# Normalising the attention outputs on VectorE from PSUM, with 32-column weighted sums and a new GpSimd order

### Which function is being tuned?

```python
h = layer_norm(x, ln1_g, ln1_b)
q, k, v = heads(h @ wq), heads(h @ wk), heads(h @ wv)       # 16 heads of 64, 512 tokens
sim = jnp.einsum('bihd,bjhd->bhij', q, k) * SCALE
attn = jax.nn.softmax(sim, axis=-1)
x = (jnp.einsum('bhij,bjhd->bihd', attn, v).reshape(b, n, H * DH) @ wo.T + bo) + x
x = cross_attention(layer_norm(x, ln2_g, ln2_b), context, wq2, wk2, wv2, wo2, bo2) + x
x = geglu_ffn(layer_norm(x, ln3_g, ln3_b), w_geglu, b_geglu, w_ffout, b_ffout) + x
```

### Which lines change?

ScalarE's copy (`sums_out`) and the buffer `Osb` go. VectorE itself multiplies the bank of the weighted sums with the spread inverses, right after `inverse_sums` of the same couple, in place of GpSimd; TensorE's next use of the bank waits for that product (`o_norm`) in place of the copy (`o_copied`). In `inverse_sums`, eight reciprocals on 32 partitions each become one on 128 partitions, which writes both halves of `Lc`, and, behind a wait for it, four on 32 partitions, which overwrite the halves that belong to another block of partitions. `weighted` issues four matmuls with 32 columns of V each instead of two with 64. On GpSimd, `zero_blocks` comes at place 20 instead of 22 and ahead of the tail's parts; the bias of the attention is added one half later, at place 17, for the other batch; and the low parts of the next layer's weights (with ScalarE's high parts) come in the couples that `NEXT_WEIGHTS` lists instead of one in each. The waits for added biases are renumbered to fit (`bias_nth`).

```diff
@@ GpSimd
             def tail(h):
...
                 bias_of(ln_nth(h, FF), b, ff_bias_row(h))
+                yield 17
+                pool.wait_ge(vec_loaded, 32 * max(2, layer_of(h - 1) + 2))
+                bias_of(ln_nth(h - 1, ATTN), batch_of(h - 1), rl[:, (layer_of(h - 1) + 1) % 2, 0, :])
                 if l + 1 < LOOP_LAYERS:
                     yield 20
                     rstd_of(ln_nth(h, ATTN), b)
-                    yield 21
+                    yield 22
                     hT_lo(h + B)
-                    yield 22
-                    pool.wait_ge(vec_loaded, 32 * max(2, l + 2))
-                    bias_of(ln_nth(h, ATTN), b, rl[:, (l + 1) % 2, 0, :])
...
             def zero_blocks(l):
-                yield 22
+                yield 20
...
-            def normalise(c):
-                pool.wait_ge(o_copied, c + 1)
-                pool.wait_ge(l_spread, c + 1)
-                if c >= PAIRS:
-                    pool.wait_ge(op_ready, nth(c // PAIRS - 1))
-                pool.tensor_tensor(On[:, c % PAIRS, :], Osb, spread[:, :], ALU.mult).then_inc(o_norm, 1)
...
-                fill = ahead if g == 0 else Filler(tail(g - 1), *([zero_blocks(l)] if b == 0 else []))
+                fill = ahead if g == 0 else Filler(*([zero_blocks(l)] if b == 0 else []), tail(g - 1))
...
                     key_sum(c, 1)
-                    if c >= 1:
-                        normalise(c - 1)
                     if c + 1 < COUPLES:
                         key_steps_lo(c + 1)
...
+        NEXT_WEIGHTS = ((), (0, 1, 2), (), (3, 4), (5,), (6, 7), (), ())
                     if b == 1 and l + 1 < LOOP_LAYERS:
-                        weights_lo(l + 1, i)
+                        for pair in NEXT_WEIGHTS[i]:
+                            weights_lo(l + 1, pair)
@@ ScalarE
-            def sums_out(c):
-                act.wait_ge(o_ready, c + 1)
-                if c >= 1:
-                    act.wait_ge(o_norm, c)
-                act.activation(Osb, ps[:, O_BANK, :], ACT.Copy).then_inc(o_copied, 1)
...
                     if c + 1 < COUPLES:
                         key_steps_hi(c + 1)
-                    if c >= 1:
-                        sums_out(c - 1)
@@ VectorE
             def inverse_sums(c):
...
-                for own in range(4):
-                    e, half = own // 2, own % 2
-                    first = Lt[32 * own:32 * own + 32, 0:T // 2].rearrange("p (n r) -> p n r", r=32)[:, :, 0]
-                    for j in (2 * e, 2 * e + 1):
-                        dve.reciprocal(Lc[32 * j:32 * j + 32, half * 8:half * 8 + 8], first).then_inc(l_rec, 1)
-                dve.wait_ge(l_rec, 8 * (c + 1))
+                first = Lt[:, 0:T // 2].rearrange("p (n r) -> p n r", r=32)[:, :, 0]
+                dve.reciprocal(Lc.rearrange("p (h n) -> p h n", h=2), first.unsqueeze(1).to_broadcast([128, 2, T // 64]))\
+                   .then_inc(l_rec, 1)
+                dve.wait_ge(l_rec, 5 * c + 1)
+                for j in range(4):
+                    other = j + 1 if j % 2 == 0 else j - 1
+                    half = other % 2
+                    dve.reciprocal(Lc[32 * j:32 * j + 32, half * 8:half * 8 + 8], first[32 * other:32 * other + 32, :])\
+                       .then_inc(l_rec, 1)
+                dve.wait_ge(l_rec, 5 * (c + 1))
...
+            def normalise(c):
+                dve.wait_ge(o_ready, c + 1)
+                dve.wait_ge(l_spread, c + 1)
+                if c >= PAIRS:
+                    dve.wait_ge(op_ready, nth(c // PAIRS - 1))
+                dve.tensor_tensor(On[:, c % PAIRS, :], ps[:, O_BANK, :], spread[:, :], ALU.mult).then_inc(o_norm, 1)
...
                         inverse_sums(c - 1)
+                        normalise(c - 1)
@@ TensorE
             def weighted(c, s):
                 if s == 0:
                     pe.wait_ge(v_done, c + 1)
                     if c >= 1:
-                        pe.wait_ge(o_copied, c)
+                        pe.wait_ge(o_norm, c)
                 pe.wait_ge(s_exp, 4 * c + s + 1)
-                for e in range(2):
-                    own = slice(D * e, D * e + D)
-                    mm = pe.matmul(ps[own, O_BANK, :], V[:, c % 2, s, own], Pt[:, c % 2, s, e, :],
+                for j in range(4):
+                    own = slice(32 * j, 32 * j + 32)
+                    mm = pe.matmul(ps[own, O_BANK, :], V[:, c % 2, s, own], Pt[:, c % 2, s, j // 2, :],
                                    start=s == 0, stop=s == TB - 1)
```

More of the change, by code:

```diff
@@ L145, in decoder_stack_kernel @@
         O_l = sb("O_l", [128, 2, T])
-        Osb, Lt = O_l[:, 0, :], O_l[:, 1, :]
+        Lt = O_l[:, 1, :]
         Lc = sb("Lc", [128, T // 32])
@@ L239, in decoder_stack_kernel @@
         l_rec, l_spread = sem("l_rec"), sem("l_spread")
-        o_ready, o_copied, o_norm = sem("o_ready"), sem("o_copied"), sem("o_norm")
+        o_ready, o_norm = sem("o_ready"), sem("o_norm")
         op_ready, o_done = sem("op_ready"), sem("o_done")
@@ L269, in ln_nth, with bias_nth @@
             return B + 3 * (h + B) + (part - 1) % 3 + 1 - (h == HALVES - 1)
+        def bias_nth(h, part):
+            if h == FIRST and part != ATTN:
+                return B + part
+            return 3 * h + (13, 8, 9)[part]
         def nth(h, n=1, i=0):
@@ L524, in first_tail @@
                 hT_lo(0)
-                yield 22
-                pool.wait_ge(vec_loaded, 64)
-                bias_of(ln_nth(h, ATTN), b, rl[:, 0, 0, :])
             def tail(h):
@@ L625, in _ @@
             key_steps_lo(0)
-            ahead = Filler(tail(-1), zero_blocks(0))
+            ahead = Filler(zero_blocks(0), tail(-1))
             for g in range(HALVES):
                 l, b = layer_of(g), batch_of(g)
-                fill = ahead if g == 0 else Filler(tail(g - 1), *([zero_blocks(l)] if b == 0 else []))
+                fill = ahead if g == 0 else Filler(*([zero_blocks(l)] if b == 0 else []), tail(g - 1))
                 for i in range(PAIRS):
@@ L985, in _ @@
                     if b == 1 and l + 1 < LOOP_LAYERS:
-                        weights_hi(l + 1, i)
+                        for pair in NEXT_WEIGHTS[i]:
+                            weights_hi(l + 1, pair)
                 fill.rest()
-            sums_out(COUPLES - 1)
             last_tail()
@@ L1135, in first_tail @@
                 dve.wait_ge(co_ready, nth(h, TB, TB - 1))
-                dve.wait_ge(bias_added, ln_nth(h, CROSS))
+                dve.wait_ge(bias_added, bias_nth(h, CROSS))
                 add_rows().then_inc(c_added, 1)
@@ L1140, in first_tail @@
                 dve.wait_ge(fo_ready, nth(h))
-                dve.wait_ge(bias_added, ln_nth(h, FF))
+                dve.wait_ge(bias_added, bias_nth(h, FF))
                 add_rows().then_inc(ff_added, 1)
@@ L1153, in tail @@
                 dve.wait_ge(op_ready, nth(h))
-                dve.wait_ge(bias_added, b + 1 if l < 0 else ln_nth(h - B, ATTN))
+                dve.wait_ge(bias_added, b + 1 if l < 0 else bias_nth(h - B, ATTN))
                 add_rows().then_inc(o_done, 1)
@@ L1221, in last_sums @@
                    .then_inc(p_late, 1)
[L1223 to L1228, removed]
             def last_tail():
@@ L1237, in last_tail @@
                 dve.wait_ge(op_ready, nth(h))
-                dve.wait_ge(bias_added, ln_nth(h - B, ATTN))
+                dve.wait_ge(bias_added, bias_nth(h - B, ATTN))
                 add_rows().then_inc(o_done, 1)
@@ L1410, in _ @@
             inverse_sums(COUPLES - 1)
-            last_normalise()
+            normalise(COUPLES - 1)
             last_tail()
```

### What does the profiler show before the change?

One profiled execution on the slowest core, in us unless ns is written; L12 is line 12 of the kernel. 1 busy time (PEld: TensorE's weight loads), 2 busy tenths in 40 slices (PEclk: granted clock), 3 DMA queues, 4 the chain that ended last, 5 costly groups with the idle time before them and its releaser, 6 DMA issues.

```text
span 1073.9 us, 16126 instructions
## 1 busy us (share of the span) xinstructions
PE 1003.3 (93%) x6020; PEld 575.1 (54%) x6020; DVE 670.2 (62%) x1450; ACT 583.0 (54%) x878; POOL 612.2 (57%) x522
## 2 busy tenths in 40 slices
PE   8899998799999999899999999998999999999978
PEld 5554655445555554455546565454654566455546
DVE  4865651567565676666765658666586656856452
ACT  3465645346665457554575545765457564665322
POOL 6324322266665767676666657658675576664621
PEclk9999999899999999999999999999999999999999
DMA  3240201000022000002001200000000000000000
GB/s 89 69 114 21 59 1 40 1 2 1 1 70 69 1 2 1 1 6 75 1 1 38 70 1 1 2 1 1 1 2 1 30 1 1 1 1 11 1 1 11
DMA packets 14078, 21.33 MB, mean 20 GB/s; under 512 B 1841, under 2 KB 11665, under 8 KB 13329
## 3 DMA queue, kind: packets, MB, share of 16 engines
q1 hardware_dynamic: 12848, 19.77, 6.1%
q10 hardware_dynamic: 1056, 0.52, 0.2%
q0 software_dynamic: 96, 0.00, 0.0%
HBM read 17.67 MB, written 0.52 MB: 17 GB/s over the span
## 4 chain that ended last, share of the span: by engine, by line
PE 56%; DVE 22%; POOL 8%; ACT 8%; issue 5%; DMA 1%; SPq 0%; POOLq 0%; ACTq 0%; DVEq 0%
PE ps L1974 10%; PE ps L1957 8%; DVE mcol L1295 5%; PE ps L1624 3%; DVE Lc L1312 3%; PE ps L1933 3%; POOL Psum L582 2%; PE ps L1761 2%; PE ps L1724 2%; ACT xhat L664 2%; PE ps L1886 2%; PE ps L1492 2%; PE ps L1919 2%; DVE stats L999 2%; PE ps L1728 2%
## 5 line engine op out<-in xcount | busy, mean ns | idle before, releaser
L1295 DVE TENSOR_REDUCE mcol<-ps 128x2 f32<-128x1024 f32 x192 | 233.0, 1214 | 140.7 <-PE ps L1933 139.5
L918 ACT ACTIVATE room<-ps 128x1024 f32<-128x1024 f32 x192 | 196.6, 1024 | 183.8 <-PE ps L1962 98.1
L582 POOL TENSOR_TENSOR Psum<-Psum,room 128x1024 f32<-128x1024 f32 x94 | 222.8, 2371 | 27.6 <-ACT room L918 24.7
L1974 PE MATMUL ps<-room,V 128*64 128x512 f32 x768 | 197.2, 614 | 0.0
L578 POOL TENSOR_TENSOR Psum<-room 128x1024 f32<-128x1024 f32 x48 | 113.4, 2363 | 118.5 <-PE ps L1995 101.8
L1957 PE MATMUL ps<-QK,KD 64*128 64x512 f32 x576 | 100.7, 427 | 5.4 <-ACT room L918 5.1
L1957 PE MATMUL ps<-QK 64*128 64x512 f32 x576 | 103.9, 411 | 0.0
L1974 PEld LDWEIGHTS ps<-room,V 128*64 128x64 f32 x768 | 42.5, 135 | 80.2 <-issue 75.0
L1933 PE MATMUL ps<-QK 64*128 64x512 f32 x384 | 84.1, 432 | 1.3 <-DVE QM L1299 0.9
L1312 DVE RECIPROCAL Lc<-O_l 32x8 f32<-32x8 f32 x384 | 74.8, 195 | 12.1
L596 POOL TENSOR_TENSOR room<-O_l,spread 128x512 f32<-128x512 f32 x47 | 60.2, 1280 | 22.9 <-issue 18.6
(11 more groups left out here) (243 smaller groups left out, 1886.8 us busy)
## 6 DMA issues: line engine op xcount, KB each, us to landing
wraw<-in_w_attn SPq DMA_DIRECT2D x3, 1024.0 KB, 6.1
wx<-in_w_cross SPq DMA_DIRECT2D x3, 1024.0 KB, 7.8
room<-in_w_attn SPq DMA_DIRECT2D x3, 1024.0 KB, 5.8
wc<-in_w_ctx SPq DMA_DIRECT2D x3, 768.0 KB, 6.0
wf<-in_w_ff SPq DMA_DIRECT2D x3, 768.0 KB, 7.3
QK<-hTl SPq DMA_DIRECT2D x32, 64.0 KB, 2.0
wqk<-in_w_qk SPq DMA_DIRECT2D x8, 129.0 KB, 2.3
wf<-in_w SPq DMA_DIRECT2D x1, 768.0 KB, 7.3
```

Of the source, the lines that this page charges most:

```text
L582: ins = pool.tensor_tensor(Psum[:, :, :], Psum[:, :, :], Pt[:, c % 2, s, :, :], ALU.add)
L918: act.activation(Pt[:, c % 2, s, :, :], ps[:, S0:S0 + 2, :], ACT.Exp, scale=SCALE).then_inc(s_exp, 1)
L1295: dve.tensor_reduce(mcol[:, :, t], ps[:, M0:M0 + 2, :], X, ALU.max, negate=True).then_inc(d_max, 1)
L1974: mm = pe.matmul(ps[own, O_BANK, :], V[:, c % 2, s, own], Pt[:, c % 2, s, e, :], start=s == 0, stop=s == TB - 1)
```

### How long did it take before?

| what | value |
|---|---|
| time, median of 3 runs | 1076.82 us (1074.39 to 1078.59) |
| the profiled execution's own time / its span | 1075.69 us / 1073.9 us |
| PE (TensorE) busy | 1003.3 us, 93% of the span |
| DVE (VectorE), ACT (ScalarE), POOL (GpSimd) busy | 670.2, 583.0, 612.2 us |
| granted TensorE clock, mean | 0.989 |
| chain that ended last | PE 56%, DVE 22%, POOL 8%, ACT 8%, issue 5% |
| GpSimd's `normalise`, L596 | 47 times, 1280 ns each, 60.2 us busy |
| ScalarE's copy to `Osb`, L924 | 48 times, 596 ns each, 28.6 us busy |
| VectorE's reciprocals, L1312 | 384 times, 195 ns each, 74.8 us busy |

### What happened to the run time?

Run time went down by 1.3%.

| what | before | after |
|---|---|---|
| time, median of 4 runs | 1076.69 us (1074.39 to 1078.59) | 1062.35 us (1062.28 to 1065.18) |
| ratio after to before, 95% interval | | 0.9866 [0.9849, 0.9883] |
| the profiled execution's own time / its span | 1075.69 / 1073.9 us | 1065.18 / 1063.4 us |
| granted TensorE clock in that execution, mean | 0.989 | 0.985 |

The kernel became 14.3 us faster. The profiled execution of the changed kernel is its slowest; the other three took 1062.3 us at a mean clock of 0.990. About 2 us of the 14.3 go with the clock: three executions of the kernel before at a mean clock of 0.990 took 1074.3 to 1074.5 us, 12 us more, and ten at 0.981 to 0.984 took 1078.2 to 1081.0 us.

What follows compares the result with a forecast made beforehand. The prediction took TensorE, busy 93% of the span, to bound the loop, so only its waits could be won: 1077 - 11 (waits for GpSimd and ScalarE) + 2 (VectorE) = 1068 us, 1056 to 1081 us eight times in ten.

Steps and rivals of the forecast that it cites:

- GpSimd's late sums: Ahead of the denominators in the loop: TensorE waits 8.2 us for GpSimd's sums; most of it was expected back.
- The zeroing's 3.8 us: GpSimd's zeroing of the blocks for the context comes earlier; most of TensorE's 3.8 us wait was expected back.
- Four matmuls of 32 columns take as long as two of 64: In TensorE's weighted sums: narrow parts run side by side, so the sum had no gain or loss for them.
- TensorE bounds the loop, so only its waits can be won: Whole loop: TensorE is busy 93% of the span, so only its waits that other engines end can be won.
- VectorE stands about even: VectorE saves 0.66 us on reciprocals, adds a 0.68 us product; next fourth maxima 0.05 us later, 2 us at most.
- A third of the 5.1 us behind the exponentials: TensorE's 5.1 us of waiting in the loop for ScalarE's exponentials: a third was expected back.

### Why was the prediction right in its range and wrong in three of its terms?

The prediction was 1068 us, in a range of 1056 to 1081 us, with faster by over 0.5% as the likeliest; measured were 1062.35 us, ratio 0.9866: 14.3 us less where 9 us less was forecast. The main cause of the gain is two parts of the change that each act alone: GpSimd's new order (alone 1068.2 us, ratio 0.9917, 9 us) and the narrow matmuls (alone 1071.2 us, ratio 0.9940, 6.5 us). The two together, with the product left on GpSimd, take 1059.1 us, ratio 0.9828. Moving the product to VectorE, which names the change, gives some 4 us of it back.

- **GpSimd's late sums, 8.2 us of TensorE's waiting, come back: right, for another reason than the one given.** The prediction saw the 1.28 us product leave GpSimd. The trace shows the larger blocker: in couple 14 (of the loop's 48 couples, counted from 0) GpSimd stood 4.89 us in front of the low part of the next half's input (`hT_lo`), which waited for ScalarE, while key sums were queued behind it. An engine that runs in program order is late by what it waits for as well as by what it does, and its idle time of 28.5 us before that operation fell to 4.0 us when the operation moved behind a key sum. The new order alone removed all of these waits. The remedy that the prediction saw works in part: with the old order and no product on GpSimd, the kernel took 1064.6 us, the waits fell to 3.0 us, and the one a layer later (couple 30) from 2.7 to 1.5 us. The two remedies cure the same waits, so they do not add up.
- **The zeroing's 3.8 us: wrong.** The prediction took the line `late` of GpSimd, for which TensorE waited 3.8 us, for the zeroing of the context's blocks. It is the normalising of the last half's cross-attention, at the kernel's end. The change does not touch it, and the wait is 3.8 us after as before. The zeroing itself, 1.81 us on GpSimd, did hold up key sums at the ends of first halves, with 0.98 us of waiting in couple 22, but that wait is one of the five that make up the 8.2 us and could not be won twice. A line number has to be looked up before its wait is booked as a gain.
- **Four matmuls of 32 columns take as long as two of 64: wrong at the joints.** A pair of weighted steps alone took 1.92 us in 32-column parts and 1.94 us in 64-column parts, as forecast. But the denominators between the weighted steps already worked in 32-column parts. With 64-column neighbours, the load of their weights came only after 0.81 us in which TensorE loaded none; with the same shape on both sides it started while the weighted matmuls ran, and the stretch from the first of these steps to the values shrank from 2.59 to 2.28 us. The sum had nothing for this; alone it was worth 6.5 us. The Trainium skill's page "TensorEngine Tiling (Array Packing)", Key Properties, states that changing the tiling mode drains TensorE. By that rule the joints should get cheaper, and the traces agree, with 0.31 us for the two joints of a couple. No run separates the draining from another cost of the change of shape.
- **TensorE bounds the loop, so only its waits can be won: wrong.** Its busy share was 93% before and after, and does not show the 0.31 us at the joints. Nor did TensorE bound all 48 couples. In 23 of them before and 29 after it was held by a ring that runs through VectorE: denominators, inverses, the fourth maxima, their turning. In couple 23 this ring took 4.88 us before and 5.04 us after. The turning came late by 9.2 us in all before and by 17.5 us after, more than the listed waits for the maxima, 4.9 and 13.8 us, since matmul records overlap and hide a part. So couples 15 to 21 took as long as changed (105.0 us) as before (105.1 us), although TensorE was busy 1.6 us less in them (101.0 against 102.6 us). With the product moved out of this ring, behind the maxima, the turning was late by 0.8 us in all and the kernel took 1047.0 us, another 15 us less. The Trainium skill's page "Perfetto Trace Analysis", in the note at its head, calls matmul busy time a bad measure of how close a kernel is to its roofline, because matmuls are pipelined; this trace agrees, with 93% beside those 15 us.
- **VectorE stands about even, 0.05 us a couple and 2 us at most: right in mechanism, too small.** The five reciprocals took 1.19 us with their waits (606.09 to 607.28), not 1.1 us, since the one on 128 partitions takes 0.25 us against 0.20 us for the small ones; and the product came 0.09 us after the spreading ended and took 0.69 us. The ring grew by 0.16 us to 5.04 us. Measured on the kernel with new order and narrow matmuls, the move costs about 4 us.
- **A third of the 5.1 us behind the exponentials: too much.** That wait is 4.3 us after; 0.8 us came back.

Misses of opposite sign made the total come out near the forecast, and that is luck: 6.5 us won at the joints that the sum did not have, against 3.8 us at the tail and some 2 us on VectorE that it had wrongly. The parts measured alone give 9 + 6.5 - 4 = 11.5 us against 14.3 us, and the clock can account for the difference. At a mean clock of 0.990 on both sides the change is worth 12 us (1062.3 against 1074.3 to 1074.5 us). At 0.987 to 0.989, over one to four executions each, the kernel before took 1075.3 to 1077.4 us, with the new order alone 1066.7 to 1068.9 us, with the narrow matmuls alone 1069.1 us and with both 1060.2 us: some 8, 7 and 16 us. So nothing here shows that the parts help each other.

### What carries over to other kernels?

Read the period of the loop from one instruction to its next occurrence, and follow the ring of waits that closes it, before trusting a busy share: work added inside that ring lengthens the loop where no other path is longer, and here the same work placed a step later was worth 15 us. A wait can hide between overlapping matmul records; the distance from start to start shows it (0.24 us unheld, 0.52 us held, without any idle time in the profile). On an engine that runs in order, put an operation that has to wait for another engine behind those whose inputs are ready. Where matmuls of different tile shapes alternate, price the joints between them and not only the matmuls.

### What did the runs show of the hardware that was not expected?

- The joint between 64-column and 32-column matmuls cost time that no matmul's record shows: a step of the same length (1.08 and 1.06 us for its records) was followed by the denominators 1.01 us after its start with 64 columns, and 0.88 us after with 32.
- A reciprocal of 128 x 16 values took 254 ns and one of 32 x 8 values 195 ns: eight times as many values in 1.3 times the time.
- The granted clock could fall in the midst of the loop. In the profiled execution of the changed kernel it was 0.53, near the lower of the two levels (1.2 and 2.4 GHz), from 585.1 to 588.7 us, right behind 32 matmuls of 96 x 64, with 1.00 on both sides; four score matmuls there took 1.22 us instead of 0.73 us, and the couple 19.4 us instead of 17.85 us. Behind the same matmuls in couples 6 and 38, and at the same place in the run with the old order, the clock stayed at 1.00. In the kernel before it was 0.58 from 456 to 460 us, behind TensorE's wait of 2.68 us in couple 14, and stayed at 1.00 behind the 2.67 us in couple 30.
